# An earlier similarity chain, short products between the stages, and W2 in 2-KB pieces with strided W1 weights

### Which function is being tuned?

```python
xn = _layernorm(x)
# attention over channels, s
xr = xn * rsqrt(mean(xn * xn) + 1e-6) * norm_weight
q, k, v = split(xr @ w_qkv.T)              # heads of 16 channels, transposed to (channels, tokens)
q, k = _l2norm(q) * exp(temperature), _l2norm(k)
attn = softmax(einsum('bhin,bhjn->bhij', q, k))
s = (attn @ v, back to tokens) @ w_out.T
# experts, g
expert = argmax(xn @ Wr);  p_max = max(softmax(xn @ Wr))
h = gelu(xn @ W1[expert] + b1[expert])     # 128 -> 512
y = h @ W2[expert] + b2[expert]            # 512 -> 128
g = silu(p_max * y)
out = x + s * g
```

### What was edited?

The similarity chain (norm products, then gq, then simT) follows the gram copy at once, and the table of b1 comes after it. Short bf16 products of 128x128 with nothing to compute stand between the stages of the chain (10, 8, 10 and 10 of them) in place of three long ones. The tile count moves to the front of the offset tables, and the offsets are read into registers eight at a time: TensorE reads the first eight after the product mid, VectorE after its first turn, and both the others ahead of the second and third turns of the loop. VectorE instead of ScalarE copies the transposes of tiles 0 and 1 and the product mid; the table of b1 is copied ahead of the first normalisations. The rows of an expert's W2 are dealt to the partitions four at a time, so that a piece is 2 KB; chunk c of the hidden layer is then every fourth column of W1 and b1, beginning with c.

```diff
 NG = NJ // GJ
 BEFORE_RANK = 2
 BEFORE_SLOTS = 12
-WARM_LOOP = 3
+WARM_GRAM = 10
+WARM_GQ = 8
+WARM_SIM = 10
+WARM_LOOP = 10
+LOAD = 8
 
 
 def attention_of(turn):
...
 
         biases = b2s[:].rearrange("p e d -> p (e d)")
         w1_v = w1.rearrange("e d f -> (e d) f")
+        w1_by_c = [w[:].rearrange("d (f c) -> d c f", c=FC) for w in w1r]
+        b1_by_c = b1s[:].rearrange("e (f c) -> e c f", c=FC)
 
         def offsets(engine, table, most, first=0, stop=NT + 1):
...
         def count_used(engine):
 
             return nc.values_load_multi_w_load_instructions(
-                e128_at[0:1, NT:NT + 1], engines=[engine], min_val=0, max_val=NT,
+                e128_at[0:1, 0:1], engines=[engine], min_val=0, max_val=NT,
                 skip_runtime_bounds_check_because="it is 16 to 23 by its construction")[1][0]
 
         def if_used(eng, used, k):
...
             sp.dma_start(wout[:], w_out).then_inc(att_w_in, 16)
             sp.dma_start(nw[:], norm_w.partition_broadcast(P)).then_inc(att_w_in, 16)
             sp.dma_start(temp[:], temperature.rearrange("h a b -> h (a b)")).then_inc(att_w_in, 16)
-            sp.dma_start(w2s[:].rearrange("f (e c d) -> f e c d", e=E, c=FC),
-                         w2.rearrange("e (c f) d -> f e c d", c=FC)).then_inc(w2_in, 16)
+            sp.dma_start(w2s[:].rearrange("f (e r) -> f e r", e=E),
+                         w2.rearrange("e (f c) d -> f e (c d)", c=FC)).then_inc(w2_in, 16)
             sp.dma_start(b1s[:], b1).then_inc(b1_in, 16)
             sp.dma_start(b2s[:], b2.partition_broadcast(P)).then_inc(b2_in, 16)
...
                 sp.dma_start(rows_v[b], xe[:, b * JB:(b + 1) * JB, :]).then_inc(rows_out, 16)
 
             sp.wait_ge(tables_ready, 1)
-            row_off = offsets(mybir.EngineType.SP, e128_at, (E - 1) * P, 0, RING)
+            used, *row_off = offsets(mybir.EngineType.SP, e128_at, (E - 1) * P, 0, LOAD)
 
             def load_w1(k):
...
 
             for k in range(RING):
                 load_w1(k)
-            row_off += offsets(mybir.EngineType.SP, e128_at, (E - 1) * P, RING, NT + 1)
+            row_off += offsets(mybir.EngineType.SP, e128_at, (E - 1) * P, LOAD, NT + 1)
             for k in range(RING, NT):
-                with if_used(sp, row_off[NT], k):
+                with if_used(sp, used, k):
                     sp.wait_ge(hT_done, k - RING + 1)
                     load_w1(k)
             def wait_late(k):
 
                 if k < NT:
-                    with if_used(sp, row_off[NT], k):
+                    with if_used(sp, used, k):
                         wait_late(k + 1)
                         sp.wait_ge(late_result_out[k - SURE], 16)
...
             et_at = mark(v.tensor_reduce(ef[:], et[:], AX_X, ALU.add))
             late_at = mark(v.tensor_scalar(late[:], slots_ps, 0.0, float(NOWHERE), ALU.is_equal, ALU.mult))
             after(et_at)
-            v.tensor_scalar(e128_at[:, 0:NT], ef[0:1, :], float(P), None, ALU.mult)
-            v.tensor_scalar(e512_at[:, 0:NT], ef[0:1, :], float(F), None, ALU.mult)
+            v.tensor_scalar(e128_at[:, 1:], ef[0:1, :], float(P), None, ALU.mult)
+            v.tensor_scalar(e512_at[:, 1:], ef[0:1, :], float(F), None, ALU.mult)
             with nc.allow_low_precision(reason="a sum of small whole numbers, and int32 holds it"):
-                v.tensor_reduce(e128_at[:, NT:], tiles_i[0:1, 1, :], AX_X, ALU.add)
-                v.tensor_reduce(e512_at[:, NT:], tiles_i[0:1, 1, :], AX_X, ALU.add)
+                v.tensor_reduce(e128_at[:, 0:1], tiles_i[0:1, 1, :], AX_X, ALU.add)
+                v.tensor_reduce(e512_at[:, 0:1], tiles_i[0:1, 1, :], AX_X, ALU.add)
             v.tensor_scalar(of_e[:], ef[0:E, :], own_e[:, 0:1], None, ALU.is_equal).then_inc(tables_ready, 1)
             after(late_at)
             v.scalar_tensor_tensor(out=to_row[:], in0=slots_ps, scalar=-1.0, in1=late[:], op0=ALU.add, op1=ALU.add
                                    ).then_inc(to_ready, 1)
-            dve.wait_ge(tables_ready, 1)
-            b_off = offsets(mybir.EngineType.DVE, e128_at, (E - 1) * P)
-            used = b_off[NT]
-
             for i in range(2):
                 dve.wait_ge(nat_done, i + 1)
                 for b in range(NB):
...
                                               in1=head_gap[:], op0=ALU.mult, op1=ALU.add)
             link(last)
             v.tensor_reduce(smin[:], sim[:], AX_X, ALU.min).then_inc(sim_ready, 1)
-            dve.wait_ge(prob_ready, 1)
-            link(v.reciprocal(pinv[:], psumA[:]))
-            for b in range(NB):
-                last = v.tensor_scalar(att[:, b, :], prob[:, b, :], pinv[:, b:b + 1], None, ALU.mult)
-            last.then_inc(att_ready, 1)
-
+            def weights():
+
+                dve.wait_ge(prob_ready, 1)
+                link(v.reciprocal(pinv[:], psumA[:]))
+                for b in range(NB):
+                    last = v.tensor_scalar(att[:, b, :], prob[:, b, :], pinv[:, b:b + 1], None, ALU.mult)
+                last.then_inc(att_ready, 1)
 
             def keep_xT(k):
...
             def normalise(k):
 
                 dve.wait_ge(row_in[k % FLIGHT], 16 * (k // FLIGHT + 1))
-                dve.wait_ge(xT_done, k - 1)
+                need(dve, xT_done, k - 1)
                 v.tensor_scalar(xns[k % 2][:], xg[:, k, 0:P], xg[:, k, RSTD:RSTD + 1], xg[:, k, SHIFTED:SHIFTED + 1],
                                 ALU.mult, ALU.add).then_inc(xn_dve, 1)
 
             def split_xT(k):
 
-                if k < EARLY:
-                    dve.wait_ge(xT_early, k + 1)
-                else:
-                    dve.wait_ge(xT_ready, k + 1 - EARLY)
+                dve.wait_ge(xT_ready, k + 1)
                 need(dve, s_done, k - RING + 1)
                 kept, hi, lo = xTs[k % XT_RING], xT_hi[k % RING], xT_lo[k % RING]
                 link(v.tensor_copy(hi[:], kept[:]))
...
                     return 0 <= k < NT
                 if i + 3 in NORM_DVE:
                     normalise(i + 3)
-                if EARLY <= i + 2 < NT:
+                if on(i + 2):
                     with if_used(dve, used, i + 2):
                         keep_xT(i + 2)
...
                     with if_used(dve, used, i - 1):
                         ffn_out(i - 1, 1 - odd)
 
+            keep_xT(0)
+            keep_xT(1)
+            weights()
+            normalise(2)
+            dve.wait_ge(mid_done, 1)
+            v.tensor_copy(mid[:], mid_ps).then_inc(mid_ready, 1)
+            used = None
+            turn(0, 0)
+            dve.wait_ge(tables_ready, 1)
+            used, *b_off = offsets(mybir.EngineType.DVE, e128_at, (E - 1) * P, 0, LOAD)
             dve.wait_ge(b2_in, 16)
-            normalise(2)
-            turn(0, 0)
 
             dve.wait_ge(mat_done, 1)
             link(v.tensor_copy(mat_hi[:], mat_ps))
             v.tensor_tensor(mat_lo[:], mat_ps, mat_hi[:], ALU.subtract).then_inc(mat_split, 1)
-            for i in range(1, NT + 2):
+            turn(1, 1)
+            for first in range(LOAD, NT + 1, LOAD):
+                b_off += offsets(mybir.EngineType.DVE, e128_at, (E - 1) * P, first, first + LOAD)
+                turn(1 + first // LOAD, 1 - first // LOAD % 2)
+            for i in range(2 + NT // LOAD, NT + 2):
                 turn(i, i % 2)
 
         @block.scalar
...
             a.activation(gram[:], gram_ps, ACT.Copy).then_inc(gram_ready, 1)
             act.wait_ge(gq_done, 1)
             a.activation(gq[:], gq_ps, ACT.Copy).then_inc(gq_ready, 1)
-            act.wait_ge(b1t_done, 1)
-            a.activation(b1t[:], b1_ps, ACT.Copy).then_inc(b1t_ready, 1)
             act.wait_ge(n2_ready, 1)
             a.activation(ni[:], n2[:], ACT.Ln).then_inc(nln_ready, 1)
             act.wait_ge(nln_ready, 1)
...
                     with if_used(act, used, i):
                         gelu(i, odd, range(FC // 2, FC))
 
-            def keep_early(k):
-
-                act.wait_ge(xT_done, k + 1)
-                a.activation(xTs[k][:], xT_ps[k % 2][:, 0:P], ACT.Copy).then_inc(xT_early, 1)
-
-            act.wait_ge(tables_ready, 1)
-            used = count_used(mybir.EngineType.Activation)
+            act.wait_ge(b1t_done, 1)
+            a.activation(b1t[:], b1_ps, ACT.Copy).then_inc(b1t_ready, 1)
             normalise(0, 0)
             normalise(1, 1)
-            keep_early(0)
-            keep_early(1)
-
             act.wait_ge(sim_ready, 1)
             for b in range(NB):
                 last = a.activation(prob[:, b, :], sim[:, b, :], ACT.Exp, bias=smin[:, b:b + 1], scale=-1.0,
...
             last.then_inc(prob_ready, 1)
 
             a.preload_act_table_set("gelu_and_others")
-            act.wait_ge(mid_done, 1)
-            a.activation(mid[:], mid_ps, ACT.Copy).then_inc(mid_ready, 1)
             act.wait_ge(b1t_ready, 1)
-            turn(0, 0)
+            gelu(0, 0, range(FC))
+            act.wait_ge(tables_ready, 1)
+            used = count_used(mybir.EngineType.Activation)
```

(64 more changed lines are left out.)

### Where does the old version spend its time?

The page is one execution under the profiler, slowest core; times in us unless marked ns, Lnnn a source line. Parts: engine busy times, 40 slices in busy tenths (PEclk is TensorE's granted clock), DMA queues, the critical chain, the costliest instruction groups (busy, mean ns, idle before and its releaser), DMA issues.

```text
span 80.7 us, 2131 instructions
## 1 busy us (share of the span) xinstructions
PE 66.0 (82%) x559; PEld 60.9 (75%) x559; DVE 57.5 (71%) x260; ACT 52.0 (64%) x163; POOL 47.0 (58%) x68
## 2 busy tenths in 40 slices
PE   4999858749595957999999999999999999997000
PEld 4986438648481844999999999999999999986000
DVE  2279796975026752984899999889998885788840
ACT  0625829601024498688899999998999978774300
POOL 6970419600576867768677568687544455334550
PEclk9999999999659999999999999999999999999995
DMA  0995999992593257347566566564353400010110
GB/s 7 287 322 166 311 292 293 343 414 119 171 380 72 69 120 226 86 173 189 98 178 162 167 177 187 166 187 164 96 149 131 149 32 31 4 41 32 41 32 1
DMA packets 8413, 12.65 MB, mean 157 GB/s; under 512 B 1295, under 2 KB 3986, under 8 KB 8400
## 3 DMA queue, kind: packets, MB, share of 16 engines
q1 hardware_dynamic: 5984, 9.59, 38.0%
q0 software_dynamic: 1216, 2.38, 11.1%
q10 hardware_dynamic: 1200, 0.53, 2.3%
HBM read 10.32 MB, written 2.36 MB: 157 GB/s over the span
## 4 chain that ended last, share of the span: by engine, by line
PE 41%; issue 21%; POOL 18%; DVE 12%; ACT 4%; POOLq 1%; ACTq 0%; DVEq 0%
POOL out_dram L392 17%; PE bank L1007 8%; PE bank L1025 8%; PE bank L861 4%; PE bank L848 3%; PE bank L956 2%; PE bank L999 2%; PE bank L953 1%; PE bank L869 1%; PE bank L1016 1%; PE bank L944 1%; DVE in_slot L528 1%; PE bank L936 1%; ACT prob L821 1%; PE bank L1018 1%
## 5 line engine op out<-in xcount | busy, mean ns | idle before, releaser
L392 POOL DMA_INDIRECT out_dram<-xg,to_row x19 | 19.1, 1006 | 15.0 <-DVE xg L654 12.3
L762 ACT ACTIVATE gs<-bank,b1t 128x128 f32<-128x128 f32 x76 | 23.0, 367 | 4.6 <-PE bank L1025 4.1
L384 POOL DMA_INDIRECT xg<-token_rows,from_row x19 | 18.3, 963 | 10.9 <-issue 5.5
L1007 PE MATMUL bank<-xTs,w1r 128*128 128x128 f32 x152 | 20.2, 277 | 0.3 <-DVE xTs L601 0.3
L1025 PE MATMUL bank<-w2s,gs 128*128 x152 | 20.0, 275 | 0.0
L1007 PEld LDWEIGHTS bank<-xTs,w1r 128*128 128x128 f32 x152 | 18.4, 192 | 0.6 <-DVE xTs L601 0.5
L1025 PEld LDWEIGHTS bank<-w2s,gs 128*128 128x128 f32 x152 | 18.5, 191 | 0.0
L771 ACT ACTIVATE th<-zs,xg 128x128 f32<-128x128 f32 x19 | 7.7, 405 | 2.5 <-DVE zs L632 2.3
L747 ACT ACTIVATE xns<-xg 128x128 f32<-128x128 f32 x16 | 7.9, 500 | 0.3 <-issue 0.3
L626 DVE SCALAR_TENSOR_TENSOR sg<-bank,xg,sg 128x128 f32<-128x128 f32 x19 | 6.5, 345 | 1.4 <-ACT sg L753 1.4
L1016 PE MATMUL bank<-mat_hi,xT_hi 128*128 128x256 f32 x19 | 6.9, 366 | 0.6 <-DVE sg L626 0.6
(11 more groups left out here) (157 smaller groups left out, 105.3 us busy)
## 6 DMA issues: line engine op xcount, KB each, us to landing
w1r<-in_L_ffn_W_dram SPq DMA_DIRECT2D x19, 256.0 KB
token_rows<-xe SPq DMA_DIRECT2D x2, 544.0 KB, 4.7
xe<-in_L_attn_x_dram SPq DMA_DIRECT2D x2, 256.0 KB, 3.5
xe<-in_L_attn_x_dram ACTq DMA_DIRECT2D x2, 256.0 KB, 4.6
b2s<-in_L_ffn_b_dram SPq DMA_DIRECT2D x1, 512.0 KB, 6.2
xg<-token_rows,from_row POOLq DMA_INDIRECT x19
out_dram<-xg,to_row POOLq DMA_INDIRECT x19, 2.4
wqkv<-in_L_attn_w_qkv_dram SPq DMA_DIRECT2D x1, 192.0 KB
```

What stands on the lines that cost most here:

```text
L384: gather = g.indirect_dma_start(xg[:, k, :], None, rows, At(ap=from_row[:, k:k + 1], axis=0))
L392: scatter = g.indirect_dma_start(out_v, At(ap=to_row[:, k:k + 1], axis=0), xg[:, k, 0:P], None, bounds_check=T - 1, oob_is_err=False)
L762: last = a.activation(gs[odd][:, c * P:(c + 1) * P], hT_ps[odd][:, c * P:(c + 1) * P], ACT.Gelu, bias=b1t[:, c, k:k + 1])
L1007: last = t.matmul(hT_ps[odd][:, c * P:(c + 1) * P], w1r[k % RING][:, c * P:(c + 1) * P], xTs[k % XT_RING][:], start=True, stop=True)
```

### What were the times without the change?

| what | us |
|---|---|
| median of 3 runs (range) | 84.21 (83.44 to 85.64) |
| the profiled execution, its own time | 82.57 |
| span of the profiled execution | 80.7 |
| TensorE products busy | 66.0 (82%) |
| TensorE weight loads busy | 60.9 (75%) |
| VectorE busy | 57.5 (71%) |
| ScalarE busy | 52.0 (64%) |
| GpSimd busy | 47.0 (58%) |

### What did the forecast say?

TensorE was taken to bound the loop from 34.5 us, its start hanging on the similarity chain. A gain of 3.4 us less 0.65 us for offset readings gave net 2.8 us off 84.2: 81.4 us, range 79.6 to 84.4.

### Faster or slower?

The edit cost 20.0% of the run time.

| | before | after |
|---|---|---|
| median, us | 83.82 (82.23 to 85.64) | 100.31 (99.14 to 101.15) |
| ratio to before (95% interval) | 1 | 1.200 (1.160 to 1.240) |
| the profiled execution, its own time, us | 82.57 | 101.15 |
| its span, us | 80.7 | 99.4 |

The kernel is 20% slower. Ratios compare the quicker executions of each kernel, while the profiled execution of after was one of its slower ones, at a lower TensorE clock ahead of the loop and at the full clock in the loop, which is what is read here.

What follows compares the result with a forecast made beforehand.

Steps and rivals of the forecast that it cites:

- the weight loads would stay as they are: W1 loads in the loop: eight stay at 0.97 us despite the step of four, judged by in_slot's 16 loads.
- the other case, a doubling: W1 loads double: 19 tiles cost about 18 us, time near 100 us; slower in all had chance 0.24.
- the earlier similarity chain: Ahead of the loop: norms about 3.8 us sooner, not all arriving; with W2's larger pieces, 3.4 us counted.
- 0.65 us to be given back: Inside the loop: two readings of eight offsets, a third of 0.97 us each.
- that wait: Ahead of the softmax: ScalarE normalises tiles 0 and 1 first, their first gather starting only at 20.95 us.
- the first gather to move forward: Ahead of the loop: W2 in larger pieces clears the queues sooner, pulling the gather from 20.95 us somewhat forward.
- the full clock for the norm products: Similarity chain: if short products hold the full clock, the norm products' 1.72 us become about 0.9.
- the 2.0 us: Ahead of gq: chain starts at the gram copy's end, skipping b1 products and 24 offsets, 1.04 + 0.97 us.

### Why was the prediction wrong?

**The main cause.** The kernel went from 83.82 to 100.31 us because chunk c of W1 became every fourth fp32 column: TensorE reads its weights with a step of 16 bytes, one load takes 327 ns in place of 192, and eight of them 1.94 us in place of 0.97. The loop is TensorE's without a gap, so each turn became 3.22 us in place of 2.25. With W1's columns side by side again and nothing else changed the kernel took 83.49 us. The layout alone, put into the kernel before, made it 99.15 us against 83.45. The new order, the copies moved to VectorE and the readings of offsets are not the cause.

**The step that failed.** I forecast 81.4 us, 2.8 us faster, on the sentence that the weight loads would stay as they are. Its support was a product of the kernel before that loads 16-bit values with a step of four at no visible price. I noted that this is 8 bytes and not 16, and put the price of the other case, a doubling, at about 18 us and a time near 100, yet my range ended at 84.4. The doubling came (0.97 to 1.94 us) and was worth 16.8 us; that the sum still met 100 is partly luck, since little of the gain counted ahead of the loop arrived. With a step of two fp32 values, 8 bytes as in that product, eight loads took 1.02 us and the kernel 84.12 us: the row held for its own step and told nothing of twice that. An untried step in an engine with no idle time deserved more weight than a likeness in elements.

The Trainium skill has the matter in "SBUF — State Buffer", section "Door 1: The DMA port swizzle": lines of 16 bytes, at least two hits in a line wanted for full bandwidth. The trace agrees: with lines of 16 bytes, two fp32 values of a line are read at 8 bytes of step (196 ns), one at 16 (327 ns). The same place goes on that one can stride for free up to 4 fp32; if that means a step of four, the trace says otherwise, and the measurement decides. The first of these sentences, with the doubling as its price, would have led to a forecast near 100 us, the second to one near 81.

The price does not hang on the rows. The b1 table loads weights with 8 rows in place of 128 and pays as much: eight loads in 1.94 us with the step, 0.96 us before. The skill's "TensorE: Matmul & The Clock Gate", section "LDWEIGHTS (loading the stationary operand)", says that the count of columns sets the time and the contraction rows do not; on the rows these figures agree, and other counts of columns were not tried.

**The chain ahead of the loop.** I counted 3.4 us for the earlier similarity chain and 0.65 us to be given back, net 2.8. Without the layout the kernel took 82.54 us, ratio 0.982 (0.976 to 0.989): about 1.5 us. The mechanism was right in the main and two terms were mis-sized.
- The gain: the transposes of simT came 2.96 us sooner (23.84 against 26.80 us), the softmax only 1.70 us (26.71 against 28.41), since ScalarE first waits for the gathers of tiles 0 and 1. I had seen that wait and taken off too little. In that profiled execution the granted clock also fell after that, to 0.66 on average from 27 to 32 us, and tile 2's W1 loads came only 0.36 us sooner (32.09 against 32.45); with W1 side by side and 1.00 from 19 to 32 us they came 1.93 us sooner.
- What is given back: I put two readings of eight offsets at a third of 0.97 us each, the wait that TensorE showed for all 24. With W1 side by side, the stretch from tile 2 to tile 5 took 1.53 us longer than before, with TensorE waiting 1.24 and 0.59 us for VectorE. VectorE stands idle 0.62 us ahead of its first copy of the matrix, where it reads eight offsets, so one reading took about twice what I had put in. The 0.97 us were only the part of TensorE's reading that its queued products did not cover (last section). How much of the 1.53 us is the reading and how much VectorE's other work was not tried.

In the profiled execution of the full change none of this arrived: the transposes of simT came at 26.82 us, before at 26.80. The b1 table stands in front of them with its loads at double price, but that is the smaller part. With the same b1 step and W1 side by side they came at 25.10 us, 1.26 us later than without the layout; the other 1.72 us went with the granted clock, 0.68 on average from 19.3 to 29 us in the one and 1.00 in the other.

**W2 in 2-KB pieces.** I expected the first gather to move forward. It did: 19.39, 19.50 and 19.71 us in the three kernels with 2-KB pieces, 20.48 and 20.95 us in two with 512-byte pieces. With 1-KB pieces it came at 20.90 us, hardly sooner. The pieces are not what made the kernel slower: with them kept and W1 side by side it took 83.49 us.

**The clock.** I made a point of the full clock for the norm products. In the profiled execution of after they took 2.02 us by the timeline (1.91 before), although short products ran up to them: the granted clock was 0.50 from 19.3 to 22 us. In that of the kernel with W1 side by side, with the same short products, it was 1.00 from 19 to 27 us and they took 1.10; there it had been 0.57 earlier, from 15 to 17 us. Without the layout it was 1.00 from 19 to 27 us too and 0.66 from 27 to 32. So the short products did not secure the clock in each execution, each trace of the new order has a low stretch somewhere ahead of the loop, and the main result does not hang on it: the middle of the loop, 42 to 70 us, had 1.00 in all six kernels.

### What carries over to other kernels?

Before weights get a step, look whether TensorE has idle time and count the bytes of the step: fp32 weights with a step of 8 bytes cost 4 ns a load here, with 16 bytes 135 ns. That bytes decide and not elements rests on one row, 16-bit weights with a step of four elements and 8 bytes: 16 loads in 0.79 us, where ten bf16 loads without a step took 0.56 to 0.66 us in the kernel without the layout. 16-bit weights with a step of 16 bytes were not tried. A layout that helps a load from memory once (with the layout alone the first gather came 1.24 us sooner) can be paid for in each turn of the loop; a step of two with 1-KB pieces cost 1% where the step of four cost 19%, but left the gather where it was. A row that is to vouch for an untried access has to match it in bytes of step.

### What was not expected of the hardware?

- Weight loads of 8 rows pay the same price for a step as those of 128: 322 ns a load in the b1 table, 327 in product 1.
- The step cost nothing where the clock was down. In the kernel before with the layout alone the b1 loads ran at a granted clock of 0.50 (the lower level, 1.2 GHz) and eight took the same 1.94 us as at 1.00 in the two others with that step, about 324 ns each. fp32 loads without a step took 192 ns at 1.00 and 333 ns at 0.50 (W1 of tiles 0 and 1, 28 to 29.7 us, without the layout). So a load with a step of 16 bytes lasted at either clock about what one without a step lasts at half of it.

```profile
19.22 1.94 PEld L946 LDWEIGHTS bank<-of_e,b1s 8*128 8x128 f32 x8 [0.35 <-issue]
```

- In the kernel before with the layout alone, the extra 1.0 us of the b1 table vanished: gq started at 21.25 us in place of 21.26, though the b1 products ran to 21.28. The reading of 24 offsets into TensorE's registers ran beside the products already queued; in the kernel before it shows as 0.97 us of waiting because those products are done sooner. The two times were not to be added, as I had done for the 2.0 us. An estimate from these rows: the reading lasts about 2.0 us (19.25 to 21.25), 0.67 us for eight offsets, near the 0.62 us in which VectorE stands idle for its eight.
